# Gather-bound product-key layer on one core: where a fill's wait stands, and which engine sums ten tiles

**Profile.** How to read it: one execution, slowest core, us unless ns; L and a number is a source line. 1 busy time by engine, 2 the same in 40 slices (tenths; PEclk the granted TensorE clock), 3 DMA queues, 4 the chain that set the end, 5 groups by cost and what they waited for, 6 DMA issues and landing times.

```text
span 13125.0 us, 99111 instructions
## 1 busy us (share of the span) xinstructions
PE 4850.9 (37%) x25608; PEld 2484.3 (19%) x25608; DVE 6257.4 (48%) x22280; ACT 2404.4 (18%) x3237; POOL 9876.6 (75%) x16484
## 2 busy tenths in 40 slices
PE   6788247714820477014820477014810000110000
PEld 3334114212310142012310242012410000100000
DVE  5556774686674356086673346086683000182000
ACT  3244013411400134011400134011400000000000
POOL 0000578888788788888788788888888888888887
PEclk8789568856855688556955688556855555555555
DMA  2102031211200312011200312011200000000000
GB/s 41 32 10 26 10 43 25 34 20 26 34 15 14 46 25 34 14 19 25 34 14 14 46 25 33 14 19 31 28 14 14 17 12 12 16 17 14 12 12 14
DMA packets 439186, 296.87 MB, mean 23 GB/s; under 512 B 190700, under 2 KB 400044, under 8 KB 438380
## 3 DMA queue, kind: packets, MB, share of 16 engines
q1 hardware_dynamic: 175032, 154.61, 7.2%
q0 software_dynamic: 262144, 134.74, 7.0%
q10 hardware_dynamic: 1440, 1.18, 0.0%
HBM read 204.96 MB, written 6.72 MB: 16 GB/s over the span
## 4 chain that ended last, share of the span: by engine, by line
POOL 74%; issue 12%; PE 7%; DMA 4%; DVE 3%; ACT 1%; SPq 0%; ACTq 0%; POOLq 0%; DVEq 0%
POOL got L179 59%; POOL nudge L187 7%; POOL got L213 4%; POOL got L207 4%; DMA got<-in_L_ffn_expert_v,expert 3%; PE ps L1393 1%; PE ps L1376 1%; PE ps L1341 1%; DVE a_part L1495 1%; PE ps L590 0%; POOL merged L221 0%; PE ps L477 0%; PE ps L602 0%; ACT a_ex L1442 0%; PE ps L753 0%
## 5 line engine op out<-in xcount | busy, mean ns | idle before, releaser
L179 POOL DMA_INDIRECT got<-in_L_ffn_expert_v,expert x8192 | 7899.2, 964 | 3186.2 <-issue 1551.1
L1790 DVE BATCH_NORM_STATS2 p_stats<-p_proj 128x6 f32<-128x256 f32 x64 | 22.1, 411 | 3911.2 <-ACT p_proj L1781 3911.2
L1763 PE MATMUL ps<-ident,merged 128*128 128x128 f32 x128 | 37.7, 411 | 4997.4 <-POOL merged L221 3872.9
L1495 DVE TENSOR_REDUCE a_part<-ps 128x1 f32<-128x512 f32 (+3 forms) x2304 | 1365.1, 639 | 318.2 <-PE ps L1341 312.0
L1442 ACT ACTIVATE a_ex<-ps 128x1024 f32<-128x1024 f32 (+2 forms) x1408 | 1317.6, 964 | 904.5 <-PE ps L1376 634.2
L1341 PE MATMUL ps<-a_ka,a_qa 96*128 96x512 bf16 (+11 forms) x3584 | 998.7, 363 | 281.9 <-DMA a_ka<-a_parts 190.3
L1763 PEld LDWEIGHTS ps<-ident,merged 128*128 128x128 f32 x128 | 21.2, 200 | 5017.3 <-POOL merged L221 3464.4
L187 POOL MEMSET nudge<- 128x1 f32 x7612 | 908.5, 119 | 3.2
L1376 PE MATMUL ps<-a_qa,a_ka 99*128 99x512 bf16 (+12 forms) x3584 | 856.4, 331 | 53.9 <-DMA a_qa<-a_mt 41.4
L1774 ACT ACTIVATE p_mT<-ps 128x256 f32<-128x256 f32 x64 | 24.5, 382 | 3976.6 <-PE ps L1763 3975.8
L1393 PE MATMUL ps<-a_ex,a_va 128*32 128x512 f32 (+3 forms) x5632 | 718.1, 582 | 59.9 <-ACT a_ex L1442 59.4
(11 more groups left out here) (319 smaller groups left out, 10144.3 us busy)
## 6 DMA issues: line engine op xcount, KB each, us to landing
got<-in_L_ffn_expert_v,expert POOLq DMA_INDIRECT x8192
a_qa<-a_parts SPq DMA_DIRECT2D x288, 128.0 KB, 11.5
a_ka<-a_parts SPq DMA_DIRECT2D x288, 128.0 KB, 12.8
e_w<-in_L_ffn_W SPq DMA_DIRECT2D x64, 128.0 KB
e_w<-in_L_ffn_W SPq DMA_DIRECT2D x8, 1024.0 KB
p_wi<-in_L_ffn_W_inT SPq DMA_DIRECT2D x12, 256.0 KB
p_wo<-in_L_ffn_W_outT SPq DMA_DIRECT2D x12, 256.0 KB
x<-in_L_attn_x SPq DMA_DIRECT2D x2, 1024.0 KB
```

The costliest lines, as they stand in the source:

```text
L179: pool.indirect_dma_start(self.got[slot][:, j, :], None, self.a["L3_ffn_expert_v"], bass.IndirectOffsetOnAxis(self.expert[:, i, col:col + ...
L1495: dve.tensor_reduce(dst, bank, AX.X, ALU.max).then_inc(s["freed"], 1)
```

**Timings so far.**

| | us |
|---|---|
| time, median of 3 (lowest to highest) | 13127.34 (13127.09 to 13132.83) |
| the profiled execution, its own time | 13126.92 |
| its span in the trace | 13125.0 |
| POOL busy | 9876.6 (75%) |
| DVE busy | 6257.4 (48%) |
| PE busy | 4850.9 (37%) |
| ACT busy | 2404.4 (18%) |

**Reference program.**

```python
top_scores, top_pos = jax.lax.top_k(prod_s_flat, K)            # K = 16 of 16*16, for each of H = 8 heads
top_expert_idx = jnp.take_along_axis(prod_i_flat, top_pos, axis=-1)
top_weights = jax.nn.softmax(top_scores, axis=-1)
sel_v = expert_v[top_expert_idx]                               # rows of 32 floats out of 16384
activation = jax.nn.sigmoid(jnp.einsum('bthd,d->bth', h, u_shared))[..., None]
weighted_v = jnp.einsum('bthk,bthkd->bthd', top_weights, sel_v)
expert_out = activation * weighted_v
...
proj = merged @ W_out.T                                        # then a layer norm
...
x = x + 0.5 * _L3_ffn_ref(_layernorm(x, axis=-1), ...)
x = x + _L3_attn_ref(_layernorm(x, axis=-1), ...)
x = x + 0.5 * _L3_ffn_ref(_layernorm(x, axis=-1), ...)
```

**Modification.** In `gather`, the wait for the fill's semaphore moves from ahead of the next fill to right behind the fill, so that it stands ahead of the next gather. For ten tiles of the last batch item (tiles 0 to 5 of its first product-key layer, 4 to 7 of its second) POOL no longer weighs and sums; it fills at those places too. A new stage, `merge_rows`, does that work: ScalarE multiplies each of a group's 64 gathered rows by its weight column, and VectorE sums each head's 16 rows in one reduction. The end is cut in two: seven tiles are finished and stored, then the last one.

```diff
+AHEAD = 6
+LATER = 4
+APART = ({T * (2 * B - 2) + t for t in range(AHEAD)} | {T * (2 * B - 1) + t for t in range(LATER, T)})
...
-            if behind and j in STEPS:
+            if behind and j in STEPS and (n - 1) // GPT not in APART:
                 self.weigh(pool, n - 1, STEPS.index(j))
             else:
-                if self.nudges:
-                    pool.wait_ge(s["nudged"], self.nudges)
                 pool.memset(self.nudge[:, :], 0.0).then_inc(s["nudged"], 1)
                 self.nudges += 1
+                pool.wait_ge(s["nudged"], self.nudges)
...
+            if n and (n - 1) // GPT in APART:
+                pool.wait_ge(s["rows_used"], n)
...
             for step in range(len(STEPS)):
-                k.weigh(pool, g1 - 1, step, True)
+                if (g1 - 1) // GPT not in APART:
+                    k.weigh(pool, g1 - 1, step, True)
...
+def merge_rows(k, layer, tiles):
...
+    @block.scalar
+    def _(act):
+        for n in groups:
...
+            if part == 0:
+                act.wait_ge(s["weights_done"], i + 1)
+            for pair in range(RG * (n + 1) // 2 - FLYING, RG * (n + 1) // 2):
+                k.landed(act, pair)
+            for j in range(RG):
+                h, kk = HG * part + j // KP, j % KP
+                last = act.activation(rows[:, j, :], rows[:, j, :], ACT.Copy, scale=k.wt[:, i % RING, h, kk:kk + 1])
+            last.then_inc(s["weighted"], 1)
+
+    @block.vector
+    def _(dve):
+        dve.wait_ge(s["rows_used"], groups[0])
+        for m, n in enumerate(groups):
+            t, part, rows = n // GPT % T, n % GPT, k.got[n % SLOTS]
+            dve.wait_ge(s["weighted"], m + 1)
+            d0 = HD * HG * part
+            dve.tensor_reduce(k.merged[:, layer % 2, t, d0:d0 + HD * HG].rearrange("p (h d) -> p h d", d=HD),
+                              rows[:, :, :].rearrange("p (h k) d -> p h d k", k=KP), AX.X, ALU.add).then_inc(s["rows_used"], 1)
...
+                else:
+                    merge_rows(k, 2 * b, range(AHEAD))
                 finish_experts(k, 2 * b, range(AHEAD))
...
-            finish_experts(k, 2 * B - 1, everything)
-            store_batch(k, out, B - 1)
+            merge_rows(k, 2 * B - 1, range(LATER, T - 1))
+            finish_experts(k, 2 * B - 1, range(T - 1))
+            store_batch(k, out, B - 1, range(T - 1))
+            merge_rows(k, 2 * B - 1, range(T - 1, T))
+            finish_experts(k, 2 * B - 1, range(T - 1, T))
+            store_batch(k, out, B - 1, range(T - 1, T))
```

More of the change, by code:

```diff
@@ L300, in load_batch, with store_batch @@
     k.end_stage()
-def store_batch(k, out, b):
+def store_batch(k, out, b, tiles=range(T)):
     s, block = k.sem, k.block
@@ L308, in _ @@
     def _(sp):
-        sp.dma_start(out[b].rearrange("(t p) n -> p t n", p=P), k.xp[:, :, :]).then_inc(s["stored"], 16)
+        t0, t1 = tiles[0], tiles[-1] + 1
+        sp.dma_start(out[b].rearrange("(t p) n -> p t n", p=P)[:, t0:t1, :], k.xp[:, t0:t1, :]).then_inc(s["stored"], 16)
         sp.wait_ge(s["stored"], 16)
@@ L1717, in choose_experts @@
     k.end_stage()
+def merge_rows(k, layer, tiles):
+    s = k.sem
+    groups = [n for t in tiles for n in range(GPT * (T * layer + t), GPT * (T * layer + t + 1))]
+    block = k.block
+    @block.scalar
+    def _(act):
+        for n in groups:
+            i, part, rows = n // GPT, n % GPT, k.got[n % SLOTS]
+            assert i in APART
+            if part == 0:
[15 more added lines that the diff above has]
+                              rows[:, :, :].rearrange("p (h k) d -> p h d k", k=KP), AX.X, ALU.add).then_inc(s["rows_used"], 1)
+    k.end_stage()
 def finish_experts(k, layer, tiles):
@@ L1842 @@
 LATE = (expert_ffn, lora_ffn, lambda k: attention(k, 2), lora_ffn)
-AHEAD = 6
 def layers(k, stages):
```

**After the run.** New time over old: 1.0427, so slower.

The changed kernel takes 13688.66 us (median of 8 executions, 13683.66 to 13692.07) against 13127.21 us of the kernel before (median of 8, 13119.59 to 13133.79), a ratio of 1.0427, 95% interval 1.0416 to 1.0438: 561 us more.

What follows compares the result with a forecast made beforehand. The prediction took POOL's own instruction stream as the bound. From 13127 us it took 158 us for the sums, counting the end and the moved wait as zero: about 12965 us, 12600 to 13200 in 8 of 10 cases.

Steps and rivals of the forecast that it cites:

- The bound: POOL's own instruction stream bounds the kernel, 74% of the chain plus 12% issue time; whatever leaves or enters counts in full.
- The gain from the sums: On POOL, 8.6 us of sums per group give way to five fills, saving 7.9 us; twenty groups give about 158 us.
- The end counted as zero: At the very end ScalarE is about 10 us slower than POOL's sums; finishing and storing one tile gives about that back.
- the moved wait, counted as zero: Between fill and gather, some 7,700 times: the signal arrives within the existing 0.19 us gap, so zero cost.
- The way to the other side: Behind POOL's fills, gap and wait add: 0.07 us x 7,700 = 540 us more, about 13510 us; chance of slower 0.22.

**Why the prediction was wrong.**

**The bound was right.** The prediction took POOL's stream of gathers, fills and sums for what sets the time, so that whatever enters or leaves it counts in full. That holds to some 10 us: the loss with the wait moved alone (704 us) less the gain with the sums moved and the end divided (150 us) is 554 us, and the whole change lost 561 us.

**The gain from the sums was right.** It counted 20 groups x 7.9 us = 158 us for the sums that leave POOL. With the wait put back where it was, and the ten tiles and the divided end as changed, the kernel took 12989.59 us against 13139.3 us beside it: 150 us less, with an interval that holds the 158. ScalarE weighs a group in 13.7 us, where the prediction allowed it 24 us, and far under the 80 us of the next group's gathers; no gather of that run waits for a slot that VectorE has to free.

**The end counted as zero was nearly right.** From the last fill to the end of the span it took 34.7 us in the changed kernel, against 36.6 us before (the last fill started at 13088.4 us of 13125.0), a gain of 2 us.

**The step that failed is the moved wait, counted as zero.** The prediction took it that the fill's signal "arrives within the gap that is there anyway". The main cause of the measured outcome is that it does not: the wait adds 0.08 us to the gap, so that the gather starts 0.27 us behind a fill instead of 0.19 us. With the wait moved alone the kernel took 13843.27 us, 704 us more than before. Of this, 7612 fills x 0.08 us are 609 us, and a rarer gap, which comes every 110 gathers, grew from mostly 0.58 to 1.79 us and made 74 us more. What costs is the waiting for a young signal, not the wait as an instruction: with a wait ahead of each gather as well, but for the fill before the last one, whose signal is over a microsecond old, the gap was 0.19 us and the kernel took 13143.18 us (ratio 1.0004, interval 0.9994 to 1.0013).

The reading behind the failed step was this. The prediction compared 0.07 us (the gap between two dependent sums on POOL) with 0.19 us (the gap ahead of a gather) and took the larger as room for the smaller. The 0.19 us turned out to be no room. The kernel before had rows that hint at it, where a gather follows a long instruction for which it doesn't wait:

```profile
13027.85 2.35 POOL L213 TENSOR_TENSOR got<-got 128x1024 f32<-128x1024 f32 x1
13030.36 0.96 POOL L179 DMA_INDIRECT got<-in_L_ffn_expert_v,expert  x1 [0.16 <-issue]
```

Beside an instruction of 2.35 us everything that can be done ahead should be done, and 0.16 us are left all the same. It seems, then, that nearly all of the gap comes only after the instruction ahead has ended, and that the wait stands ahead of that part or within it. What the added 0.08 us consist of, the signal's way or a part of the preparation that ran beside the fill before, no run separates.

The way to the other side that the prediction named had the mechanism: gap and wait add, 0.07 us x 7,700 = 540 us, with the sums' gain taken off 13510 us. It fell 179 us short of the measured time: 77 us are 0.01 us x 7,700, 74 us the rarer gap, 8 us the gain of 150 instead of 158 us. The 20 us left over weren't traced. The prediction's range ended at 13200 us, so it left out the very time of this way, though it gave slower a chance of 0.22.

The trace of the kernel before held one more row that spoke for adding. The first gather of all really had to wait, for VectorE's chosen rows:

```profile
1442.20 0.23 DVE L1701 CAST expert<-p_expf 128x128 uint32<-128x128 f32 x1
...
1442.72 1.15 POOL L179 DMA_INDIRECT got<-in_L_ffn_expert_v,expert  x1 [1432.95 <-DVE expert L1701]
```

The cast ends at 1442.43 us and the gather starts at 1442.72, 0.29 us later: a gather that had to wait for a signal came 0.1 us later than one that follows a fill without waiting. The signal crosses engines there, so it is no exact price for a signal of POOL's own, but 0.29 is close to the 0.27 us measured, and it is far from 0.19.

The Trainium skill, page "Advanced Engine Details and Errata", section "Network/Comms", gives 50 to 100 ns for reading a semaphore's value from a sequencer on this chip. The runs agree as to size, with 0.08 us for each wait; that this reading is what the 0.08 us consist of, none of them shows.

**What stays open.** What happens every 110 gathers, and why the gap is three times as wide with the moved wait, wasn't isolated. It comes at the same gather numbers in all five traces, whether fills or sums stand between the gathers. Behind a sum's step of 1.27 us or longer it doesn't show (gap 0.16 us); behind the shorter steps of 0.46 and 0.73 us it shows with the moved wait (0.94 and 0.67 us), though a gather behind a sum's step waits for no fill. So the wait for a young signal can't be all that lengthens it. The Trainium skill, page "Runtime: NRT & Kernel Launch", section "Instruction fetch mechanics", says that an engine's instructions are fetched ahead in blocks of 256 and that crossing a block's boundary is mostly hidden. A boundary would come at a fixed place in this way, but the traces speak against it. From one of these places to the next the trace has 220 to 228 instructions of POOL in the kernel before and 275 to 282 with the wait moved, and the place didn't shift by a gather. It goes by the count of gathers, not by that of instructions.

**What to carry to other kernels.**

A wait on an engine's own last instruction is not free because the next instruction starts late anyway: the wait and that late start can add, as they did here. Put such a wait where its signal is old, behind the next long instruction, or let two buffers take turns and wait one behind; in a loop met thousands of times 0.08 us decided the time here. And when a change has two parts, price each by itself: a sure 150 us were lost under an unmeasured 704.

**What the runs showed of the hardware.**

- Waiting for the signal of a fill that POOL has only just issued delays the following indirect DMA by 0.08 us (gap 0.27 instead of 0.19 us); waiting for one that is over a microsecond old delays it by nothing that shows.
- In POOL's stream a longer gap comes every 110 indirect DMAs, however many instructions stand between them (some 222 or some 276). Behind a fill it is mostly 0.54 to 0.58 us with no gather waiting for a young signal and 1.79 us with the moved wait; behind a sum's step of 1.27 us or longer it is 0.16 us, as at any other gather there.
- Some 4,000 more wait instructions in POOL's stream, whose signals had long come, cost nothing that shows (ratio 1.0004, 0.9994 to 1.0013).
- ScalarE's 64 multiplies of 128x32, 306 ns each, took 13.7 us in a row, 0.21 us apiece: they overlap, and the mean duration overstates what one costs by nearly a half.
